# Bias as a row of W1, nine expert tiles in the drain, and W1's chunks prepared two per image

**Trace summary.** How to read it: one execution, slowest core, us unless ns; L and a number is a source line. 1 busy time by engine, 2 the same in 40 slices (tenths; PEclk the granted TensorE clock), 3 DMA queues, 4 the chain that set the end, 5 groups by cost and what they waited for, 6 DMA issues and landing times.

```text
span 320.0 us, 6559 instructions
## 1 busy us (share of the span) xinstructions
PE 266.3 (83%) x1507; PEld 226.3 (71%) x1508; DVE 229.3 (72%) x658; ACT 130.9 (41%) x269; POOL 184.9 (58%) x276
## 2 busy tenths in 40 slices
PE   0376999998999988330299999999999999869996
PEld 0244988987889878230188887877878788559996
DVE  4934575987688576536158888888888988858894
ACT  1322758654674574340022332332332333246661
POOL 0006669698788788878413233233277777788820
PEclk9997999999999999955589999999999999969999
DMA  6665475265442661798224544564544443399922
GB/s 198 179 249 163 184 247 158 76 218 172 148 133 77 226 198 66 216 363 293 89 69 133 172 140 142 179 198 148 174 139 148 148 164 132 137 374 383 402 84 70
DMA packets 32884, 57.51 MB, mean 180 GB/s; under 512 B 4766, under 2 KB 23982, under 8 KB 32622
## 3 DMA queue, kind: packets, MB, share of 16 engines
q1 hardware_dynamic: 24256, 39.76, 38.9%
q0 software_dynamic: 4656, 14.46, 12.0%
q10 hardware_dynamic: 3950, 3.04, 3.0%
HBM read 38.45 MB, written 20.63 MB: 185 GB/s over the span
## 4 chain that ended last, share of the span: by engine, by line
PE 61%; POOL 12%; DMA 8%; DVE 7%; issue 5%; SPq 4%; ACT 2%; DVEq 0%; ACTq 0%; POOLq 0%
PE bank L1234 31%; PE both L1266 8%; PE both L1094 6%; POOL rows_in L659 5%; PE bank L1103 4%; PE both L1219 3%; POOL w_lo L630 2%; PE bank L1258 2%; SPq L365 2%; PE bank L1192 2%; POOL rstd L645 2%; DMA w_raw<-w1T 2%; DMA pair<-by_token 1%; DMA work<-consts 1%; DMA rows_in<-pads 1%
## 5 line engine op out<-in xcount | busy, mean ns | idle before, releaser
L1234 PE MATMUL bank<-w_hi,xT 128*128 x312 | 107.4, 409 | 1.4 <-DVE xT L1013 1.4
L1234 PEld LDWEIGHTS bank<-w_hi,xT 128*128 128x128 f32 x312 | 59.2, 190 | 14.9 <-issue 2.1
L1234 PE MATMUL bank<-w_lo,xT 128*128 x156 | 62.2, 399 | 0.0
L563 ACT ACTIVATE e_b<-e_b 128x512 f32<-128x512 f32 x39 | 24.7, 633 | 84.5 <-DVE e_b L1021 84.5
L1094 PE MATMUL both<-gray_r,front_w 128*128 128x512 f32 x144 | 42.3, 444 | 15.3 <-DVE gray_r L779 15.3
L630 POOL TENSOR_TENSOR w_lo<-w_raw,w_hi 128x256 fp32r<-128x256 f32 x64 | 48.7, 793 | 0.0
L1094 PEld LDWEIGHTS both<-gray_r,front_w 128*128 128x128 f32 x144 | 29.3, 212 | 21.6 <-issue 12.8
L710 POOL DMA_INDIRECT by_token<-e_a,work x20 | 19.5, 977 | 38.2 <-DVE work L1011 37.2
L710 POOL DMA_INDIRECT by_token<-work x19 | 18.6, 976 | 27.4 <-DVE work L1011 25.6
L1021 DVE TENSOR_TENSOR e_b<-bank,b_all 128x512 f32<-128x512 f32 x39 | 26.9, 691 | 9.8 <-issue 5.2
L1234 PEld LDWEIGHTS bank<-w_lo,xT 128*128 128x128 f32 x156 | 29.9, 192 | 5.4
(11 more groups left out here) (147 smaller groups left out, 511.6 us busy)
## 6 DMA issues: line engine op xcount, KB each, us to landing
w_raw<-w1T SPq DMA_DIRECT2D x16, 512.0 KB, 4.3
pair<-by_token SPq DMA_DIRECT2D x16, 512.0 KB, 6.1
shared<-x SPq DMA_DIRECT2D x8, 768.0 KB, 6.9
e_in<-rows_in SPq DMA_DIRECT2D x38, 129.0 KB, 2.1
b_all<-b SPq DMA_DIRECT2D x8, 512.0 KB, 9.2
resid<-work SPq DMA_DIRECT2D x8, 256.0 KB, 3.8
work<-resid SPq DMA_DIRECT2D x16, 128.0 KB, 2.4
out<-result ACTq DMA_DIRECT2D x16, 128.0 KB, 2.6
```

The source lines that it names most:

```text
L563: act.activation(e_b[:, p], e_b[:, p], ACT.Tanh, scale=0.5).then_inc(S["e_sig_made"], 1)
L1234: last = pe.matmul(ps[:, :], xT_e[:, p, g, k, :], (w1_hi, w1_lo)[f][:, ds(off + k * 2 * H + col, H)], start=(n == 0), stop=(n == 3 * KD - 1))
```

**Old kernel.**

| | before |
|---|---|
| median of 3 runs | 323.23 us (321.14 to 324.52) |
| profiled execution: its time, its span | 321.79 us, 320.0 us |
| TensorE busy (PE) | 266.3 us, 83% |
| VectorE busy (DVE) | 229.3 us, 72% |
| GpSimd busy (POOL) | 184.9 us, 58% |
| ScalarE busy (ACT) | 130.9 us, 41% |

**Reference program.**

```python
h = (conv(gray, scharr).abs()).sum(axis=1) / 2
h = h + attention(layernorm(h))                    # blocks of 16 tokens, width 256
x = layernorm(h)
p = softmax(x @ Wg.T); top 2, divided by their sum  -> comb
for e in range(8):                                 # H = 512
    a, b = split(x @ W1[e].T + b1[e])              # W1[e]: 1024 x 256
    out = out + ((a * sigmoid(b)) @ Wo.T + bo) * comb[..., e]
h = h + out
```

**Modification.** Layer-normalised rows sum to zero. The last feature is therefore left out and replaced by a constant 1; the last row of each expert's W1 is subtracted from its other rows (a new subtraction by VectorE on each chunk, with a broadcast of that row loaded for each expert), and b1 takes its place as the last row, so the product holds the bias. The gate's weights are treated likewise. The broadcast loads of b1 and the two additions of b1 for each tile go. ScalarE's Tanh reads PSUM, and VectorE's product writes its own buffer.

A first table is made from the counts of the first four images: nine tiles that are sure to be full. Tiles 0 to 3 are placed in the steps after the last convolution, tiles 4 to 8 behind the last rank, and the second table covers the remaining 30. W1's chunks are prepared two per image in the first six images, then one per image. The addition of the output bias to the residual moves from GpSimd to VectorE.

```diff
...
+SOON_IMAGES = 4
+SOON = -(-(SOON_IMAGES * SIZE * TOP - EXPERTS * (P - 1)) // P)
+LATE = MAX_TILES - SOON
...
-    SPLIT_AT = [(0, 1), (2, 3), (4, 5), (6, 7), (8,), (9,), (10,), (11,), (12,), (13,), (14, 15)]
+    SPLIT_AT = [(0, 1), (2, 3), (4, 5), (6, 7), (8, 9), (10, 11), (12,), (13,), (14,), (15,), ()]
...
-        def load_b1(experts):
-            for e in experts:
-                sp.dma_start(b1_all[:, e * 2 * H:(e + 1) * 2 * H], b1[e].partition_broadcast(P)).then_inc(S["b1_in"], 16)
         def load_chunk(c):
             if c >= NW:
                 sp.wait_ge(S["w1_hi_made"], c - NW + 1)
-            sp.dma_start(w1_raw(c), w1_chunk(c)).then_inc(w1_in[c % NW], 16)
+            e, k = divmod(c, KD)
+            if k == 0:
+                if e == EXPERTS - 1:
+                    sp.wait_ge(S["conv_done"], 2 * IMAGES)
+                elif e >= 2:
+                    sp.wait_ge(S["w1_based"], KD * (e - 1))
+                sp.dma_start(base_of(e), w1T[D - 1, e, :].partition_broadcast(P)).then_inc(base_in[e % 2], 16)
+                sp.dma_start(w1_raw(c), w1T[0:P, e, :]).then_inc(w1_in[c % NW], 16)
+            else:
+                sp.dma_start(w1_raw(c)[0:P - 1], w1T[P:D - 1, e, :]).then_inc(w1_in[c % NW], 16)
+                sp.dma_start(w1_raw(c)[P - 1:P], b1[e:e + 1, :]).then_inc(w1_in[c % NW], 16)
...
+                sp.wait_ge(S["tables_made"], 1)
+                for n in range(NX):
+                    sp.wait_ge(scattered[n], 16 * 4 * len(range(n, SOON_IMAGES, NX)))
+                for j in range(2):
+                    load_rows(sp, row_of(sp, j), j)
             if s == IMAGES + 1:
-                sp.wait_ge(scattered[(NX - 1) % NX], 64 * scatters(NX - 1))
-                load_b1(range(EXPERTS - 1, EXPERTS))
...
         def split_high(c):
-            act.wait_ge(w1_in[c % NW], 16 * (c // NW + 1))
+            act.wait_ge(S["w1_based"], c + 1)
             act.activation(w1_hi[:, c * 2 * H:(c + 1) * 2 * H], w1_raw(c), ACT.Copy).then_inc(S["w1_hi_made"], 1)
...
+                cols = slice(0, D - norm)
+                last = act.activation(dst[:, t, cols], rows[:, t, cols], ACT.Identity, bias=shift_by[:, norm, t:t + 1],
                                       scale=rstd[:, norm, t:t + 1])
             last.then_inc(S[made], 1)
...
+        def e_gate(j, p, b, first=False):
+            act.wait_ge(S["e_b_done"], j + 1)
+            if not first:
+                act.wait_ge(S["e_out_made"], j - 1)
+            act.activation(e_b[:, p], b[:, :], ACT.Tanh, scale=0.5).then_inc(S["e_sig_made"], 1)
...
         u = IMAGES - 1
         scatter(u - 3)
         inverse_deviation(1, u - 1, "mv2_made", "rstd2_made")
         set_tokens(u - 1)
-        split_low(CHUNKS - 4)
+        split_low(CHUNKS - 2)
         scatter(u - 2)
         inverse_deviation(1, u, "mv2_made", "rstd2_made")
         set_tokens(u)
-        split_low(CHUNKS - 3)
+        e_scatter(0)
+        split_low(CHUNKS - 1)
+        e_scatter(1)
         scatter(u - 1)
+        e_scatter(2)
         scatter(u)
-        split_low(CHUNKS - 2)
-        split_low(CHUNKS - 1)
-        def c_bias(t):
-            for half in range(2):
-                if t or half:
-                    pool.wait_ge(S["c_biased"], 2 * t + half)
-                pool.tensor_scalar(bias_part, bo_all[:, half * P:(half + 1) * P], wsum[:, t:t + 1], None, ALU.mult)\
-                    .then_inc(S["c_bias_part"], 1)
-                pool.wait_ge(S["c_bias_part"], 2 * t + half + 1)
-                row = res_in[:, t * D + half * P:t * D + (half + 1) * P]
-                pool.tensor_tensor(row, row, bias_part, ALU.add).then_inc(S["c_biased"], 1)
...
-                e_a[j % 4], None).then_inc(e_stored[j % 4], 16)
-            if j == MAX_TILES - 1 - TILES:
-                pool.wait_ge(S["wsum_made"], IMAGES)
-                pool.wait_ge(S["small_in"], 80)
-                pool.wait_ge(S["c_res"], 16 * TILES // 2)
-            if j >= MAX_TILES - 1 - TILES and (MAX_TILES - 1 - j) % 2 == 0 and j < MAX_TILES - 1:
-                c_bias((j - (MAX_TILES - 1 - TILES)) // 2)
-        pool.wait_ge(S["c_res_late"], 16 * TILES // 2)
-        for t in range(TILES // 2, TILES):
-            c_bias(t)
...
+        def w1_base(c):
+            e, k = divmod(c, KD)
+            dve.wait_ge(w1_in[c % NW], w1_in_of(c))
+            dve.wait_ge(base_in[e % 2], 16 * (e // 2 + 1))
+            rows = slice(0, P - k)
+            dve.tensor_tensor(w1_raw(c)[rows], w1_raw(c)[rows], base_of(e)[rows], ALU.subtract).then_inc(S["w1_based"], 1)
...
+        def e_product(j, p, a):
+            dve.wait_ge(S["e_sig_made"], j + 1)
+            dve.wait_ge(S["e_a_done"], j + 1)
+            if j >= 4:
+                dve.wait_ge(e_stored[j % 4], 16 * (j // 4))
+            dve.scalar_tensor_tensor(e_out[j % 4], e_b[:, p], 1.0, a[:, :], ALU.add, ALU.mult).then_inc(S["e_out_made"], 1)
...
+            if s < IMAGES:
+                for c in SPLIT_AT[s]:
+                    w1_base(c)
+            if s == SOON_IMAGES + 3:
+                soon_table()
...
+                e_low(1, 1, soon_et[1])
+                e_product(0, 0, ps_a[0])
+            if s == IMAGES + 2:
+                e_low(3, 1, soon_et[1])
+                e_product(2, 0, ps_a[0])
...
+        def c_bias(t):
+            dve.wait_ge(c_res[t % 2], 16 * (t // 2 + 1))
+            row = res_in[:, t * D:(t + 1) * D]
+            dve.scalar_tensor_tensor(row, bo_all[:, :], wsum[:, t:t + 1], row, ALU.mult, ALU.add).then_inc(S["c_biased"], 1)
...
+            if u in (SOON_IMAGES - 1, IMAGES - 1):
+                pe.matmul(ps_count, ones[:, :], earlier[:, 2 * u + 2, :], start=True, stop=True)
...
+        def half(j, p, need, ps, col, done, read, free):
+            off = (need - KD) * 2 * H
+            pe.wait_ge(S["w1_lo_made"], need)
+            pe.wait_ge(S["e_split"], j + 1)
+            if not (isinstance(free, int) and free == 0):
+                pe.wait_ge(S[read], free)
+            for n, (g, f, k) in enumerate(three(range(KD))):
+                last = pe.matmul(ps[:, :], xT_e[:, p, g, k, :], (w1_hi, w1_lo)[f][:, ds(off + k * 2 * H + col, H)],
+                                 start=(n == 0), stop=(n == 3 * KD - 1))
+            last.then_inc(S[done], 1)
+        def soon_gate_half(j, p, need):
+            half(j, p, need, ps_b[0], H, "e_b_done", "e_sig_made", j)
+        def soon_half(j, p, need):
+            half(j, p, need, ps_a[0], 0, "e_a_done", "e_out_made", j)
...
+                soon_half(0, 0, need)
+                e_transpose(1, 1, soon_et[1])
+            if s == IMAGES + 1:
+                soon_half(1, 1, need)
+                e_transpose(2, 0, soon_et[0])
+                need = chunks_for(2)
+                soon_gate_half(2, 0, need)
+                soon_half(2, 0, need)
+                e_transpose(3, 1, soon_et[1])
...
+        for j in range(4, SOON):
+            need = chunks_for(j)
+            if 4 < j < SOON - 1:
+                e_transpose(j + 1, (j + 1) % 2, soon_et[(j + 1) % 2])
+            soon_gate_half(j, j % 2, need)
+            soon_half(j, j % 2, need)
+            if j == 4:
+                e_transpose(5, 1, soon_et[1])
+        pe.wait_ge(S["tables_made"], 2)
+        pe.wait_ge(S["rank_read"], IMAGES)
+        pe.wait_ge(S["xn2T_made"], IMAGES)
+        e_transpose(SOON, 1, ps_et[1])
...
```

More of the change, by code:

```diff
@@ L146, in _build @@
     HALO = 18
[L147 to L148 removed]
+    shared, wv_all, gray_all, halo_all, bv_all, xn2_2, xT_e_all, e_out_all, _, e_b_all, e_in_all = overlaid(
+        4096 + 2 * KD * D + 4 * GW + 2 * SIZE + 2 * P + D + 2 * ROW,
         [("shared", 4096, F32), ("wv", 2 * KD * D, F32R), ("gray_r", 4 * GW, F32R), ("halo", 2 * SIZE + 2 * P, F32R),
[L150 removed]
+         ("bv_all", D, F32), ("xn2_2", 2 * ROW, F32)],
+        [("xT_e", 4 * KD * P, F32R), ("e_out", 4 * H, F32), ("between", 1024 + 2 * KD * D, F32), ("e_b", 2 * H, F32),
+         ("e_in", 2 * ROW, F32)])
     xs_img = shared[:, 0:3072].rearrange("p (b c t w) -> p b c t w", b=2, c=3, t=2)
@@ L179, in _build @@
     e_b = e_b_all[:, :].rearrange("p (b h) -> p b h", b=2)
-    e_a = [a[:, n * H:(n + 1) * H] for a in (e_a_all[:, :], work[:, 4096:4096 + 2 * H]) for n in range(2)]
+    e_out = [e_out_all[:, n * H:(n + 1) * H] for n in range(4)]
     xT = sb("xT", [P, 2 * KD * SIZE], F32R)
     xT_f = xT[:, :].rearrange("p (g k n) -> p g k n", g=2, k=KD)
-    xT_e = xT[:, :].rearrange("p (b g k n) -> p b g k n", b=2, g=2, k=KD)
+    xT_e = xT_e_all[:, :].rearrange("p (b g k n) -> p b g k n", b=2, g=2, k=KD)
     sumT = [a[:, :].rearrange("p (g k t) -> p g k t", g=2, k=KH) for a in (sum_0, xT)]
@@ L223, in _build @@
     tiles_f = sb("tiles_f", [P, EXPERTS])
+    soon = sb("soon", [P, EXPERTS + 1])
+    soon_start = sb("soon_start", [P, EXPERTS])
+    late_f = sb("late_f", [P, EXPERTS])
+    rows_i = sb("rows_i", [P, EXPERTS], I32)
     one8 = sb("one8", [P, EXPERTS])
     ends = sb("ends", [P, EXPERTS])
```

(225 more changed lines are left out.)

178 lines of the change are left out of this document (78 added, 100 removed).

**After the run.** New time over old: 1.351, so slower.

The changed kernel takes 436.52 us (434.48 to 437.42, four runs) against 322.97 us before: 1.351 times as long, 95% interval 1.342 to 1.360. Its profiled span is 432.7 us.

The account below looks back on a forecast made before the run. The prediction took the kernel as limited in turn by the front's chain of engines, an almost idle drain, TensorE's product stage and a tail. 323 - 22 - 2.5 + 13 gave about 311 us; it forecast 310 us, 299 to 321.

Parts of the forecast that it names:

- a gain of 22 us in the drain: Drain: nine tiles placed in TensorE's waiting give most of 27 us, less about 5 us of lengthened chain; near 22 us gained.
- 2.5 us at the end of the stores: Last stores of products: GpSimd no longer computes bias rows between them, a gain of 2 to 3 us.
- a loss of 13 us in the front: Front: 6 to 7 us for GpSimd's chunks, 6 us for VectorE's subtraction and a further broadcast; 13 us lost in all.
- The strongest way to a slower kernel that the prediction named: Front: VectorE, in order, waits for late broadcasts and delays convolution in every image; 30 us lost, ending at 328 us.
- The saving: Product stage: nine tiles moved out at 3.02 us of TensorE each, 27 us if the front kept its pace.
- What the four early tiles cost the last images: Drain, between the last images' steps: four tiles lengthen the chain of these images by about 5 us.
- The five tiles behind the last rank: Drain, while tables, scatters and loads are under way: five tiles cover the wait of some 15 us in full.
- VectorE's subtraction: Front: a row subtracted from each of 12 chunks, estimated 1.4 us each, ahead of ScalarE's split; about 1 us an image.
- the first broadcast: Front, first image: it also waits for a further broadcast; with VectorE's subtraction this makes 6 us more.
- GpSimd's second chunk in the fifth and sixth image: Front, 64 to 80 us, GpSimd busy 14.30 of 16 us: a chunk costs 3.2 us, adding 6 to 7 us.

**Why the prediction was wrong.**

310 us were forecast, 299 to 321, from a gain of 22 us in the drain, 2.5 us at the end of the stores, and a loss of 13 us in the front. The measured time is 436.5 us.

**The main cause is the shape of one load, for which the sum had no term.** To make room for b1 as the last row of each expert's W1, the odd chunks are loaded as 127 rows instead of 128. From 35 to 43 us, while 127 rows were loaded, the 16 DMA engines did one engine's worth of work (6.4% of their time), at 26 GB/s: an estimated 20 us for 508 KB. The sync queue could not finish issuing the DMA behind it for 8 to 20 us, and the edge rows that each image's convolution needs stand in that queue: TensorE waited 79.1 us for them in all, against 2.7 us before. There are eight such loads, seven of them ahead of the last convolution. With the same rows loaded as 112 and 15 the changed kernel took 329.3 us instead of 436.5; with the kernel before given 127 rows and nothing else it went from 321.4 to 429.7 us. The two differences, 107 and 108 us, agree. The strongest way to a slower kernel that the prediction named was that VectorE waits for late broadcasts and so delays each convolution, 30 us in all and 328 us at the end. Each convolution was delayed, but by another transfer and on another path, the sync queue with its edge rows, and by more than three times as much. The prediction nowhere asked how the new shape would be transferred. Why 127 rows are slowed, and 126 or 112 rows are not, is not shown.

**With that load mended the kernel is still slower than before, so the rest of the sum was wrong too.** Each of its four runs (325.5 to 331.6 us) lies above all seven of the kernel before (320.3 to 323.4 us). Read between common points of the two profiled executions, kernel before against the changed kernel with the mended load:

| stretch | before, us | mended, us | difference | forecast |
|---|---|---|---|---|
| front, to the last edge matmul of the convolution | 109.0 | 127.4 | +18.5 | +13 |
| from there to the last rank | 34.9 | 50.2 | +15.3 | +5 |
| last rank to the first tile of the steady product stage | 15.4 | 23.3 | +7.9 | 0 |
| from there to the first transpose of the last stage | 123.5 | 92.7 | -30.8 | -27 and -2.5 |
| last stage | 37.3 | 34.7 | -2.6 | none |
| span | 320.0 | 328.3 | +8.3 | -11.5 |

*The saving was right.* The stretch of the product stage is 30.8 us shorter, where 29.5 were forecast. Nine tiles less at 3.02 us are 27.2 us of it. Between the last product and the first transpose of the last stage TensorE waited 3.8 us before; mended, the last product ends at 292.03 and the transpose starts at 293.62 us, 1.6 us apart. That fits stores that come sooner with no bias rows of GpSimd among them, but it was not tried by itself. The timeline of the kernel before (start, us, engine, line and operation, idle time and releaser in brackets):

```profile
278.55 0.40 PE L1234 MATMUL bank<-w_hi,xT 128*128 x1
282.71 1.53 PE L1258 MATMUL bank<-cst,weighed 128*128 128x128 f32 x5 [3.76 <-DVE weighed L1049]
```

*What the four early tiles cost the last images was mis-sized: the stretch grew by 15.3 us, where 5 were forecast.* In the chain of waits of the mended kernel their matmuls stand in line with the images' own steps:

```profile
152.24 1.66 PE both L1262 x6
...
155.38 1.39 PE both L1262 x6
...
158.23 1.66 PE both L1262 x6
...
161.55 1.50 PE both L1262 x6
...
171.52 2.92 PE both L1262 x6
```

These pieces add up to 9.1 us. The last took 2.92 us where another six matmuls took 1.39, at a granted clock that averaged 0.80 from 168 to 173 us, against 1.00 from 153 to 168 us. VectorE's making of the first table also stands in the chain, 2.4 us from 127.96 to 130.41 us, ahead of the last image's sums; the sum had no term for it. The rest of the 15.3 us was not taken apart. On TensorE the steps of the last images came after the tile placed before them: the six matmuls at 158.23 us ended at 159.89, and an image's own step began there. Those holes were waits of a chain of dependent steps, and what was put into them lengthened the chain.

*The five tiles behind the last rank did not cover the wait in full.* They cost 15 us of TensorE, and the stretch had been 15.4 us long, most of it waiting; but waits remained between them (timeline of the mended kernel, same columns):

```profile
179.49 0.50 PE L1262 MATMUL both<-w_hi,xT_e 128*128 x1 [1.66 <-DVE xT_e L847]
...
186.05 0.50 PE L1262 MATMUL both<-w_hi,xT_e 128*128 x1 [3.06 <-DVE xT_e L847]
...
190.30 0.44 PE L1235 MATMUL bank<-cst,e_in 128*128 128x128 f32 x2 [1.18 <-DMA e_in<-rows_in]
```

The longest of these waits goes back to ScalarE, which copies a tile's transposed rows before VectorE splits them. In this stretch ScalarE's queue issues writes of padding rows, and VectorE waits for the copy:

```profile
179.76 4.42 ACTq L318 DMA_DIRECT2D rows_in<-pads  x4
...
185.26 0.22 DVE L845 SCALAR_TENSOR_TENSOR work<-e_in,work 128x1 int32<-128x1 f32 x1 [3.46 <-ACT xT_e L500]
```

The copies start at 184.77 us, behind these writes. The wait of 1.18 us is for rows whose load was issued at 186.23 us, behind the sync queue's own writes of padding rows (180.24 to 185.36 us).

*The front's price was mis-sized, 18.5 us for 13.* VectorE's subtraction took 1.42 us for each chunk, as forecast (1.4), but it stands ahead of ScalarE's split, of the sums of the convolution and of the next image's gray split, all in order. Cut to 16 of 1,024 columns, the front ended 10.8 us sooner and the kernel took 319.1 us in one run, where the forecast had put 6 us on VectorE and the first broadcast together. Of the 7.7 us that then remain, 4.2 us are there by the second image. VectorE waits 2.08 us for the second chunk's load ahead of the first image's sums, which start 2.3 us late; so the wait that the forecast named for the first image is real, at the chunk's own load rather than at a broadcast, and the other 1.9 us were not taken apart. Between the second and the sixth image nothing is added, and the last two images add 3.6 us. The 6 to 7 us forecast for GpSimd's second chunk in the fifth and sixth image were thus at most 3.6 us by the last convolution. GpSimd's splits stand in the chain of waits of those last two images, from 83.28 and from 98.23 us, which fits, but that share was not tried by itself.

**What to carry to other kernels.**

When a load loses or gains a row, look at the count and not only at the bytes: here 508 KB in 127 rows needed an estimated 20 us at the measured 26 GB/s, where 512 KB in 128 rows landed in 4.3 us (median in the kernel before), and cutting them into 112 and 15 brought 107 us back. The slow transfer also held what was issued behind it in the same queue (issues of 8 to 20 us), so read the queue's own rows (small DMAs with long issues) before you blame the engines that wait. And before work is moved into a hole, ask what made the hole: if it is a chain of dependent steps that come back to the same engine, the moved work can be added to that chain, as 9.1 us were here.

**What had not been expected of the hardware.**

The issue of a 4 KB load took up to 19.93 us on the sync queue behind the 127-row load, and 0.23 us without it. So here the transfer at 26 GB/s, one DMA engine's worth of work, also held up the issuing of what stood behind it, and not only its own landing.

GpSimd's subtraction of 128x256 values was slower when VectorE subtracted whole chunks of W1 in the same stretch. Groups by line, the changed kernel with the mended load in 60 to 125 us, then the same with VectorE's subtraction cut to 16 columns in 60 to 117 us:

```profile
L673 POOL TENSOR_TENSOR w_lo<-w_raw,w_hi 128x256 fp32r<-128x256 f32 x35 | 32.2, 954 | 0.0
...
L841 DVE TENSOR_TENSOR w_raw<-w_raw,base 128x1024 f32<-128x1024 f32 x4 | 5.0, 1238 | 0.0
```

```profile
L673 POOL TENSOR_TENSOR w_lo<-w_raw,w_hi 128x256 fp32r<-128x256 f32 x31 | 22.5, 759 | 0.0
```

954 against 759 ns is a quarter more (the kernel before had 829 ns in 50 to 109 us). Some of the 10.8 us may have gone this way, and the runs do not separate it; nor do they show what the two engines share.
